# Attention and mixture-of-experts kernel: four more pairs of tiles by seven products, their preparation beside the first eight tiles

## The chip, the cores and the metric

One core of a Trainium2 chip runs the whole kernel. The metric is the device time of one launch in microseconds (us).

## What is computed

The input is x, 8192 tokens of 512 numbers (two batches of 4096). Each token is normalised, and three terms are added:

```python
xn = _layernorm(x, axis=-1)
x = x + _L0_attn_ref(xn, ...) + _L0_ffn_ref(xn, ...)
# attention: 32 heads of 16, linear, no softmax over tokens
qkv = relu(einsum('bnc,oc->bno', x, qkv_weight)); q, k, v = ...
vk = einsum('bnhe,bnhd->bhed', [v, 1], k)
y = (q . vk, divided by its last row) @ proj_weight.T + proj_bias
# ffn: encoder, router, two of eight experts for each token, decoder, layer norm
spikes = sigmoid(x @ enc_w + enc_b); cont = spikes @ s2c_w + s2c_b
probs = softmax(relu(cont @ r_w1 + r_b1) @ r_w2 + r_b2); topw, topi = top_k(probs, 2)
moe_out = sum of the two experts' outputs, weighted
dec = sigmoid(sigmoid(moe_out @ c2s_w + c2s_b) @ dec_w + dec_b), then layer norm
```

## The kernel before

The program runs four stages one after the other. `front` (line 292) handles 16 blocks of 512 tokens: layer norm, a transposition of x, the encoder and the router's logits. `keyvalue` (line 940) handles 64 tiles of 128 tokens: keys, values and the running sum of their outer products. Two more stages compute the experts and the decoder; the change does not touch them. Nearly every product is made of three matmuls on a high and a low part of each operand (`x_hi*w_hi + x_hi*w_lo + x_lo*w_hi`).

**Front.** TensorE transposes x in four chunks for each block into two banks bT used in turn (line 502). ScalarE copies a chunk to the high part `xs` (line 422), and, for the blocks in `IN_PAIRS`, a second time whole to `xt` (line 432). VectorE then subtracts to get the low part (lines 623 to 627); line 626 makes it wait for the `xt` copy as well. SyncE stores `xs` to `xs_scratch` and `xt` to `xf_scratch`. The encoder's matmuls (lines 111 to 113) of the next block wait for the low parts. `IN_PAIRS` holds 11 blocks: 1 to 7 and 10 to 13.

**Key and value, one tile at a time** (tiles 0 to `PAIR0`-1 = 15, and 60 to 63). TensorE order, from line 1177 on: 12 matmuls for K, 8 for the outer products of the tile before (`outer`, lines 1196 and 1197), whatever `beside` adds, 12 matmuls for V. For each result ScalarE writes the high part (`kh` line 1090, `v` line 1093) and VectorE the low part (`kl` line 1282, `v` line 1287). K and V use three banks in turn; a bank is free when VectorE has written the low part of what was in it (`free`, line 1160). `outer(n)` waits for both low parts of tile n. Tile 0's K and V are already computed at the end of `front`.

**Beside the single tiles** VectorE also works at:

- the dispatch of tokens to experts (`dispatch_dve`, line 838), a generator of 20 steps. Steps 1 to 10 choose the two experts, 11 to 16 are prefix sums over the tiles, 17 to 20 give places and indices (`idx_out`). VectorE takes two steps between the key and the value of a tile, at tiles 0 to 4 and 7 to 11. TensorE adds two counting matmuls at tiles 5 and 6.
- `weight_sums` (line 1297): the combinations ta to td of the weights. Four subtractions of 128x1024 at tiles 4 and 5 (lines 1302 to 1308), then a low part for each (line 1313) at tiles 7 to 10. These low parts count up the semaphore `wl_out`, to `W_WP` when td is done.

**Pairs** (tiles `PAIR0` = 16 to `PAIR1` = 60, pairs q = 8 to 29). K and V of two tiles take seven products of six matmuls (`pair`, line 1222; matmuls at lines 934 to 936) in place of eight (Strassen's scheme in Winograd's form). Products M1, M6, M7, M5, M2, M3, M4 run in this order, with the outer products between them. M6, M7, M5 and M3 need sums of whole x: `sums` (line 1327, four subtractions or additions of 128x256 on VectorE), then the high part on ScalarE (`high`, line 1104) and the low part on VectorE (`low`, line 1291). x comes as `xf` from `xf_scratch`, 0.5 MB a pair. These are prepared one pair ahead, except for the first pair, whose `sums` and `low` come after tile 15. TensorE's first pair begins with `pe.wait_ge(S["wl_out"], W_WP)` (line 1245), ahead of M1. A gpsimd queue sends 128 indirect DMAs of tokens (`scatter`, line 1026), from tile 13 on. `xf`, `part` and `ss` lie in memory that the dispatch used, so loads of the first two `xf`, and ScalarE's first copy of M1, wait for the indices (lines 997 and 1113).

**The spare bank bX** also serves the end of the first batch, beside pairs: transposition at tile 34, four projections by `wp` (`project_pe`, `project_act`, `project_dve`) at tiles 36, 37, 38, 39, a last step at 40 (`X_KS` = `CLOSE_AT` + 8). The projection at an odd tile follows the even one's directly on TensorE, and first waits until ScalarE and VectorE (line 821) have emptied the bank. `wp` is loaded at the stage's start and split at tiles 20 to 23.

Of the kernel before, what the change touches and what calls it, by code (L numbers as in the profile page):

```python
# [49 lines left out]

KV_ORDER = (14, 15, 8, 9, 10, 11, 12, 13, 1, 2, 3, 4, 5, 6, 7, 0)

PAIR0, PAIR1 = 16, 60
IN_PAIRS = sorted(KV_ORDER[PAIR0 // NT:PAIR1 // NT])


# [70 lines left out]
def place(nc):  # L127
# [64 lines left out]
        put("A", f"es{i}", [P, 2 * EH + 2], F32R)  # L192


    split("BbeC", "wp", [P, KC, DIM])
    for n in ("kh", "kl"):
        put("Bbe", n, [P, 2, DIM], F32R)
    put("Bbe", "v", [P, 2, KC, VROW], F32R)
    for n in "abcd":
        split("Bb", "t" + n, [P, 2, DIM])  # L200
    put("b", "ss", [P, 2, 4, 2, P], F32R)
    for i in range(4):
        put("b", f"part{i}", [P, DIM])
    for i in range(2):
        put("b", f"xf{i}", [P, KC, 2 * P])
    put("BbeC", "total", [P, KC, VW])
    put("BbeC", "mask", [P, HG, HD])
    for n in ("num", "numm"):
# [83 lines left out]
def front(nc, d, T, S, both):  # L292
    with ExitStack() as ctx:
# [126 lines left out]
        @block.scalar  # L420
        def _(act):
            def turn(i, c):
                act.wait_ge(S["turned"], i * KC + c + 1)
                if c == 0 and i >= 2:
                    act.wait_ge(S["enc_done"], (i - 1) * HC)
                    act.wait_ge(S[f"xs_stored{i % 2}"], 16 * (i // 2))
                act.activation(xs[i % 2][:, 0, c, :], bT[c % 2][:, :], ACT.Copy).then_inc(S["xh_out"], 1)
                if i in IN_PAIRS:
                    k = IN_PAIRS.index(i)
                    if c == 0:  # L430
                        wait(act, S["xt_stored"], 16 * (k - 1))
                    act.activation(T[f"xt{k % 2}"][:, c, :], bT[c % 2][:, :], ACT.Copy).then_inc(S["xt_out"], 1)

            def weights(n, c):
                act.activation(T[n + "_h"][:, c, :], T[n + "_raw"][:, c, :], ACT.Copy).then_inc(S["wh_out"], 1)

            def encode(i, m):
                n = i * HC + m
                act.wait_ge(S["enc_done"], n + 1)
                wait(act, S["spl_out"], n - 1)  # L440
                act.activation(T["sp_t"][:, m % 2, :], bE[m % 2][:, :], ACT.Tanh, bias=T["enc_b"][:, m:m + 1],  # L441
                               scale=0.5).then_inc(S["sp_out"], 1)
                act.wait_ge(S["sp_out"], n + 1)
                wait(act, S["s2c_done"], n - 2)
                act.activation(T["sph"][:, n % 3, :], T["sp_t"][:, m % 2, :], ACT.Copy).then_inc(S["sph_out"], 1)  # L445

            def content(i):
                act.wait_ge(S["s2c_done"], i * HC + HC)
                if i == 0:
                    act.wait_ge(S["prepared"], 9)  # L450
                wait(act, S["ctr_done"], i)
                wait(act, S["contl_out"], i)
                act.activation(T["cont"][:, :], bS[:, :], ACT.Identity, bias=T["s2c_b"], scale=0.5)\
                    .then_inc(S["cont_out"], 1)

            def router(i):
                act.wait_ge(S["rt1_done"], i + 1)
                wait(act, S["rhl_out"], i)
                act.activation(T["rh"][:, :], bR[:, :], ACT.Relu, bias=T["r_b1"]).then_inc(S["rh_out"], 1)

            for n in range(KC + 1):
                if n < KC:
                    act.wait_ge(S[f"w_in{n}"], 16)
                    weights("enc", n)
                if n:
                    turn(0, n - 1)
            act.wait_ge(S["s2c_in"], 16)
            act.activation(T["s2c"][:, :, 0:MOE], T["s2c_raw"][:, :, 0:MOE], ACT.Copy).then_inc(S["wh_out"], 1)
            act.wait_ge(S["cols_in"], 16)
            act.wait_ge(S["prepared"], 3)  # L470
            for i in range(NB):
                for m in range(HC):
                    encode(i, m)
                    if m == 1 and i:
                        content(i - 1)
                    if m == 3 and i:
                        router(i - 1)
                    if i == 0 and m == 3:
                        act.wait_ge(S["b_done"], 3)
                        act.activation(T["b1h"][:, :], bC[0:NJ, 0:P], ACT.Copy).then_inc(S["b1h_out"], 1)  # L480
                    if i + 1 < NB:
                        if i == 0 and m >= 4:
                            turn(1, m - 4)
                        elif i and m % 2:
                            turn(i + 1, m // 2)
                    if 1 <= i <= 8 and m == 6:
                        n, c = KV[i - 1]
                        act.wait_ge(S[n + "_in"], 16)
                        weights(n, c)
                    if i >= 8 and m == 4:  # L490
                        e = i - 8
                        raw1, raw2, es, es2 = expert(e)
                        act.wait_ge(S[f"e_in{e % 2}"], 32 * (e // 2) + 32)
                        wait(act, S[f"es_stored{e % 2}"], 48 * (e // 2))
                        act.activation(es[:, 0:EH], raw1[:, :], ACT.Copy).then_inc(S["esh_out"], 1)
                        act.activation(es2[:, :, 0:MOE], raw2[:, :, :], ACT.Copy).then_inc(S["esh_out"], 1)
            content(NB - 1)
            router(NB - 1)

        @block.tensor  # L500
        def _(pe):
            def turn(i, c):
                n = i * KC + c
                pe.wait_ge(S["norm_out"], i * NT + NT)
                wait(pe, S["xl_out"], n - 1)
                for t in range(NT):
                    k = pe.transpose(bT[c % 2][:, t * P:(t + 1) * P], x[i % 2][:, t, c * P:(c + 1) * P], ident[:, :])
                k.then_inc(S["turned"], 1)
# [88 lines left out]
        def _(dve):  # L597
# [24 lines left out]

            def turn(i, c):
                dve.wait_ge(S["xh_out"], i * KC + c + 1)
                if i in IN_PAIRS:
                    dve.wait_ge(S["xt_out"], IN_PAIRS.index(i) * KC + c + 1)
                dve.tensor_tensor(xs[i % 2][:, 1, c, :], bT[c % 2][:, :], f32(xs[i % 2][:, 0, c, :]), ALU.subtract)\  # L627
                    .then_inc(S["xl_out"], 1)

# [134 lines left out]

RANK_AT, CLOSE_AT = 5, TT // 2
SCATTER_AT = 13

W_T = KC + 1 + 2 * KC  # L770
W_WP = W_T + 4

T_AT, T_ORDER = 5, (3, 3, 4, 4)
W_DEC = W_WP + KC


# [163 lines left out]
def keyvalue(nc, d, T, S, both):  # L940
# [3 lines left out]
    with ExitStack() as ctx:  # L944
# [5 lines left out]
        part = [T[f"part{i}"] for i in range(4)]  # L950
        HALF = TT // 2

        X_RANK, X_CNT, X_TURN, X_M, X_KS = RANK_AT, RANK_AT + 1, CLOSE_AT + 2, CLOSE_AT + 4, CLOSE_AT + 8
        Q0, Q1 = PAIR0 // 2, PAIR1 // 2

        S2, S3, S1, S4 = range(4)
# [26 lines left out]
        def _(sp):  # L983
            for n, k, c in (("ta", 0, 0), ("tb", 1, 0), ("tc", 1, 2), ("td", 0, 2)):
                sp.dma_start(T[n + "_raw"][:, :, :], d["wkv"][k].rearrange("p (c n) -> p c n", c=KC)[:, c:c + 2, :])\
                    .then_inc(S["w_in3"], 16)
            sp.dma_start(T["wp_raw"][:, :, :], d["wqp"][1].rearrange("p (c n) -> p c n", c=KC)).then_inc(S["w_in0"], 16)
            for p in range(2, NB):
                if p - 2 < PAIR0 // NT:
                    sp.wait_ge(S["v_done"], (p - 2) * NT + NT)  # L990
# [2 lines left out]
                sp.dma_start(f32(xs[p % 2][:, :, :, :]), d["xs"][KV_ORDER[p]]).then_inc(S[f"xsb_in{p % 2}"], 16)  # L993
                if PAIR0 // NT <= p < PAIR1 // NT:
                    for q in (2 * p, 2 * p + 1):
                        if q < Q0 + 2:
                            sp.wait_ge(S["idx_out"], 2)
                        else:
                            sp.wait_ge(S["sl_out"], split_done(q - 2, S4))
                        sp.dma_start(xf[q % 2][:, :, :], d["xf"][KV_ORDER[p]][:, :, q % 2 * 2 * P:(q % 2 + 1) * 2 * P])\  # L1000
                            .then_inc(S[f"xf_in{q % 2}"], 16)
            for t in range(4):
# [11 lines left out]
        def _(pool):  # L1014
# [25 lines left out]
                scatter(2)  # L1040

            pool.wait_ge(S["idx_out"], 2)
            for n in range(SCATTER_AT, PAIR0):
                beside(n)
            for q in range(Q0, Q1):
                for u in (U3, K_EVEN, K_ODD):
                    pool.wait_ge(S["post_out"], sum_done(q, u))
# [11 lines left out]
        def _(act):  # L1059
            def beside(n):  # L1060
# [20 lines left out]
                    act.activation(T["wp_h"][:, c, :], T["wp_raw"][:, c, :], ACT.Copy).then_inc(S["wh_out"], 1)  # L1081
                if n == X_TURN:
                    turn_act(act, T, S, 0, bX)
                if X_M <= n < X_M + KC:
                    project_act(act, T, S, 1, 0, n - X_M, bX)
                if n == X_KS:
                    spread_act(act, T, S, 1, 0, bX)

# [20 lines left out]
            def pair(q):  # L1109
                n = 2 * q  # L1110
                act.wait_ge(S["mul_done"], product_done(q, M1))
                if q == Q0:
                    act.wait_ge(S["idx_out"], 2)
                else:
                    act.wait_ge(S["kl_out"], n - 1)
                act.activation(part[0][:, :], pair_bank(q, M1)[:, :], ACT.Copy).then_inc(S["m1_out"], 1)
                if q + 1 < Q1:
# [29 lines left out]

            for n in range(PAIR0):
                single(n)
            for s in range(4):  # L1150
                high(Q0, s)
            for q in range(Q0, Q1):
                pair(q)
            for n in range(PAIR1, TT):
# [4 lines left out]
        def _(pe):  # L1159
# [41 lines left out]
            def beside(n):  # L1201
# [10 lines left out]
                if n == X_TURN:  # L1212
                    pe.wait_ge(S["count_out"], 3)
                    turn_pe(pe, T, S, 0, bX)
                if X_M <= n < X_M + KC:
                    wait(pe, S["ml_out"], n - X_M)
                    project_pe(pe, T, S, 0, n - X_M, bX)
                if n == X_KS:
                    pe.wait_ge(S["ml_out"], KC)
                    spread_pe(pe, T, S, 0, bX)  # L1220
# [58 lines left out]
        def _(dve):  # L1279
# [36 lines left out]
            def beside(n):  # L1316
                if n == X_TURN:
                    turn_dve(dve, T, S, 0, bX)
                if 20 <= n < 20 + KC:
# [1 line left out]
                    dve.wait_ge(S["wh_out"], W_WP + c + 1)  # L1321
                    dve.tensor_tensor(T["wp_l"][:, c, :], T["wp_raw"][:, c, :], f32(T["wp_h"][:, c, :]), ALU.subtract)\
                        .then_inc(S["wl_out"], 1)
                if X_M <= n < X_M + KC:
                    project_dve(dve, T, S, 1, 0, n - X_M, bX)

            def sums(q):

# [57 lines left out]
            dispatch = dispatch_dve(dve, T, S)  # L1386
            for n in range(PAIR0):
                key(n, bank(n, 0)[:, :])
                if n < RANK_AT or X_CNT < n:
                    next(dispatch, None)  # L1390
                    next(dispatch, None)
                value(n, bank(n, 1)[:, :], n)
                weight_sums(n)
            sums(Q0)
            for s in range(4):
                low(Q0, s)
            for q in range(Q0, Q1):
                pair(q)
            key(PAIR1 - 1, part[2][:, :])
# [780 lines left out]
```

## Time and profile before

| | us |
|---|---|
| median of 3 runs | 1892.42 |
| lowest, highest | 1892.19, 1892.52 |
| profiled execution, its own time | 1892.0 |
| its span in the trace | 1890.3 |
| TensorE busy in the span | 1846.1 |
| VectorE busy | 1243.2 |
| ScalarE busy | 815.3 |
| GpSimd busy | 408.5 |

The stage `keyvalue` lies at about 491 to 890 us of the span; its single tiles end at 591, its pairs begin there. In the profile PE is TensorE's matmuls, PEld its weight loads, DVE VectorE, ACT ScalarE, POOL GpSimd, SP SyncE. Matmuls overlap: one takes 0.39 us but the next starts 0.23 us after it, so a product is timed from start to start.

### The profile page before, as it was taken

Reading aid. Unit: us, or ns where it says so; the run is one execution under the profiler, and the core shown is the slowest. Engines: PE = TensorE matmul, PEld = TensorE weight load, DVE = VectorE, ACT = ScalarE, POOL = GpSimd, SP = SyncE. Lnnn points to the kernel's source line nnn. Section 1 sums busy time; section 2 is a strip of 40 time slices with the busy share of each in tenths; the row PEclk is TensorE's granted clock in tenths of the full one; section 3 lists DMA queues with packets and bytes.
Section 4 is the critical chain, followed back from the end, with each engine's and each line's share of the span. In section 5 each row is a group of like instructions: output and inputs, shape, how many; then the busy total and the mean of one; then the engine's idle time right before and its main releaser. Section 6 shows DMA issues by size and latency. Waiting matters only on the chain. (4 is left out here: it accounts for less than half of the span.)

```text
span 1890.3 us, 25374 instructions
## 1 busy us (share of the span) xinstructions
PE 1846.1 (98%) x8792; PEld 1527.1 (81%) x8792; DVE 1243.2 (66%) x2344; ACT 815.3 (43%) x1407; POOL 408.5 (22%) x467
## 2 busy tenths in 40 slices
PE   7999999999999998999999999999999999999997
PEld 6888888888788887887788788888888888888886
DVE  6555565564565887883898755666666666666667
ACT  4555545555222443432787623333333333333333
POOL 2000000000003554540100142222222223333331
PEclk9999999999999999999999999999999999999999
DMA  6642424533313443432788522222222222222211
GB/s 226 241 192 111 195 95 179 203 140 131 121 57 142 151 150 136 151 137 68 208 249 276 158 85 72 95 94 95 94 94 95 94 95 79 81 92 84 95 51 67
DMA packets 105149, 244.70 MB, mean 129 GB/s; under 512 B 30576, under 2 KB 52928, under 8 KB 97472
## 3 DMA queue, kind: packets, MB, share of 16 engines
q1 hardware_dynamic: 96752, 234.53, 34.7%
q0 software_dynamic: 8272, 8.57, 1.6%
q8 instruction: 71, 1.16, 0.3%
q14 instruction: 54, 0.44, 0.1%
HBM read 160.47 MB, written 82.58 MB: 129 GB/s over the span
## 5 line engine op out<-in xcount | busy, mean ns | idle before, releaser
L639 DVE TENSOR_TENSOR spl<-sp_t,sph 128x512 fp32r<-128x512 f32 x128 | 88.6, 692 | 189.4 <-ACT sph L445 189.4
L111 PE MATMUL AB_E<-xs,enc_h 128*128 128x512 f32 x512 | 208.1, 406 | 3.4 <-DVE xs L627 3.4
L113 PE MATMUL AB_E<-xs,enc_h 128*128 128x512 f32 x512 | 200.6, 392 | 0.0
L112 PE MATMUL AB_E<-xs,enc_l 128*128 128x512 f32 x512 | 200.3, 391 | 0.0
L1898 PE MATMUL D_D<-dec_h,rateh 128*128 128x512 f32 x512 | 200.1, 391 | 0.0
L1899 PE MATMUL D_D<-dec_l,rateh 128*128 128x512 f32 x512 | 199.8, 390 | 0.0
L1900 PE MATMUL D_D<-dec_h,ratel 128*128 128x512 f32 x512 | 199.3, 389 | 0.0
L441 ACT ACTIVATE sp_t<-AB_E,cols 128x512 f32<-128x512 f32 x128 | 88.2, 689 | 208.1 <-PE AB_E L113 205.3
L1030 POOL DMA_INDIRECT slots_scratch<-ctok,idx x128 | 129.6, 1013 | 216.0 <-DVE part L1347 98.7
L1741 POOL DMA_INDIRECT ga<-eo_scratch,idx x64 | 66.4, 1037 | 485.3 <-DVE ratel L2004 466.2
L1797 ACT ACTIVATE rate<-D_Y,cols 128x512 f32<-128x512 f32 x128 | 87.9, 687 | 120.8 <-PE D_Y L1879 120.8
L2004 DVE TENSOR_TENSOR ratel<-rate,rateh 128x512 fp32r<-128x512 f32 x128 | 88.1, 688 | 63.6 <-ACT rateh L1805 63.6
L111 PEld LDWEIGHTS AB_E<-xs,enc_h 128*128 128x128 f32 x512 | 96.6, 189 | 27.2 <-DVE xs L627 9.9
L113 PEld LDWEIGHTS AB_E<-xs,enc_h 128*128 128x128 f32 x512 | 96.5, 188 | 21.1
L1898 PEld LDWEIGHTS D_D<-dec_h,rateh 128*128 128x128 f32 x512 | 96.1, 188 | 21.0
L1900 PEld LDWEIGHTS D_D<-dec_h,ratel 128*128 128x128 f32 x512 | 96.1, 188 | 20.9
L1899 PEld LDWEIGHTS D_D<-dec_l,rateh 128*128 128x128 f32 x512 | 96.1, 188 | 20.5
L112 PEld LDWEIGHTS AB_E<-xs,enc_l 128*128 128x128 f32 x512 | 96.9, 189 | 17.6
L1748 POOL TENSOR_TENSOR xd<-xd,bias 128x512 f32<-128x512 f32 x64 | 82.6, 1292 | 31.5 <-ACT q L1779 17.0
L390 POOL TENSOR_TENSOR ve<-mv,eps 128x4 f32<-128x4 f32 x15 | 3.0, 199 | 387.2 <-DVE mv L612 387.2
L1649 DVE SCALAR_TENSOR_TENSOR hidl<-C_H,hidh 128x512 fp32r<-128x512 f32 x117 | 80.1, 685 | 5.6 <-ACT hidh L1527 1.3
L1805 ACT ACTIVATE rateh<-rate 128x512 fp32r<-128x512 f32 x128 | 81.0, 633 | 4.1
(421 smaller groups left out, 4756.4 us busy)
## 6 DMA issues: line engine op xcount, KB each, us to landing
xs_scratch<-xs SPq DMA_DIRECT2D x16, 2048.0 KB, 8.1
xsd<-xs_scratch SPq DMA_DIRECT2D x15, 2048.0 KB, 7.9
xs<-xs_scratch SPq DMA_DIRECT2D x14, 2048.0 KB
wt<-ew_scratch SPq DMA_DIRECT2D x39, 513.0 KB, 3.8
xd<-in_x SPq DMA_DIRECT2D x16, 1024.0 KB, 5.4
out_y<-out SPq DMA_DIRECT2D x64, 256.0 KB, 2.0
x<-in_x SPq DMA_DIRECT2D x15, 1024.0 KB, 5.4
xf_scratch<-xt SPq DMA_DIRECT2D x11, 1024.0 KB, 10.1
```

The source lines that it names most:

```text
L111: pe.matmul(out, w_hi, x_hi, start=start, stop=False)
L112: pe.matmul(out, w_lo, x_hi, start=False, stop=False)
L113: return pe.matmul(out, w_hi, x_lo, start=False, stop=stop)
L441: act.activation(T["sp_t"][:, m % 2, :], bE[m % 2][:, :], ACT.Tanh, bias=T["enc_b"][:, m:m + 1], scale=0.5).then_inc(S["sp_out"], 1)
L639: dve.tensor_tensor(T["spl"][:, n % 3, :], T["sp_t"][:, m % 2, :], f32(T["sph"][:, n % 3, :]), ALU.subtract)\
L1030: pool.indirect_dma_start(d["slots"][:, :], bass.IndirectOffsetOnAxis(ap=T["idx2" if second else "idx1"][:, t:t + 1], axis=0), T["ctok"][: ...
L1748: pool.tensor_tensor(x[i % 3][:, t, :], x[i % 3][:, t, :], T["bias"][:, :], ALU.add).then_inc(S["xb_out"], 1)
L1797: act.activation(rate[:, k % 2, :], bY[:, :], ACT.Tanh, bias=T["c2s_b"][:, k:k + 1], scale=0.5)\
L1898: pe.matmul(bD[t][:, :], rateh[:, n % 3, o], T["dec_h"][:, k, :], start=(k == 0), stop=False)
L1899: pe.matmul(bD[t][:, :], rateh[:, n % 3, o], T["dec_l"][:, k, :], start=False, stop=False)
L1900: m = pe.matmul(bD[t][:, :], ratel[:, n % 3, o], T["dec_h"][:, k, :], start=False, stop=(k == HC - 1))
L2004: dve.tensor_tensor(ratel[:, n % 3, :], rate[:, k % 2, :], f32(rateh[:, n % 3, :]), ALU.subtract)\
```

## The change

`PAIR0` becomes 8: tiles 8 to 59 are 26 pairs, and `IN_PAIRS` holds 13 blocks, 1 to 13.

- Dispatch: 3, 3, 4, 0, 0, 4, 3, 3 steps at tiles 0 to 7 in place of two at a time. The counting matmuls move to tiles 3 and 4, the weight sums to tiles 1 and 2, their low parts to tiles 4 to 7.
- The first pair's `sums` come on VectorE after tile 6's value and low part of a weight, its `high` on ScalarE after tile 6, ahead of tile 7, and its `low` on VectorE inside tile 7, after the dispatch's last steps.
- In `front` the whole copy `xt` is made later by ScalarE (`keep`), after VectorE's low part. VectorE no longer waits for it, TensorE does, before it writes the bank again.
- The four projections are at tiles 36, 38, 40, 42, the last step at 44.
- `xf`, `ss` and two of the `part` buffers have memory of their own beside the dispatch; `wp` has none until later, and is loaded ahead of the third pair's `xf`, after the indices are done.

```diff
-PAIR0, PAIR1 = 16, 60
+PAIR0, PAIR1 = 8, 60
...
-    split("BbeC", "wp", [P, KC, DIM])
+    split("beC", "wp", [P, KC, DIM])
...
-    put("b", "ss", [P, 2, 4, 2, P], F32R)
+    put("Bb", "ss", [P, 2, 4, 2, P], F32R)
     for i in range(4):
-        put("b", f"part{i}", [P, DIM])
+        put("Bb" if i > 1 else "b", f"part{i}", [P, DIM])
     for i in range(2):
-        put("b", f"xf{i}", [P, KC, 2 * P])
+        put("Bb", f"xf{i}", [P, KC, 2 * P])
...
                 act.activation(xs[i % 2][:, 0, c, :], bT[c % 2][:, :], ACT.Copy).then_inc(S["xh_out"], 1)
+
+            def keep(i, c):
+
                 if i in IN_PAIRS:
                     k = IN_PAIRS.index(i)
+                    act.wait_ge(S["xl_out"], i * KC + c + 1)
                     if c == 0:
                         wait(act, S["xt_stored"], 16 * (k - 1))
                     act.activation(T[f"xt{k % 2}"][:, c, :], bT[c % 2][:, :], ACT.Copy).then_inc(S["xt_out"], 1)
...
                     encode(i, m)
+                    if m == 0 and i:
+                        keep(i, KC - 1)
+                    if i + 1 < NB:
+                        if i == 0 and m > 4:
+                            keep(1, m - 5)
+                        elif i and m in (2, 4, 6):
+                            keep(i + 1, m // 2 - 1)
...
                 wait(pe, S["xl_out"], n - 1)
+                wait(pe, S["xt_out"], sum(k // KC in IN_PAIRS for k in range(n - 1)))
...
                 dve.wait_ge(S["xh_out"], i * KC + c + 1)
-                if i in IN_PAIRS:
-                    dve.wait_ge(S["xt_out"], IN_PAIRS.index(i) * KC + c + 1)
...
-RANK_AT, CLOSE_AT = 5, TT // 2
-SCATTER_AT = 13
+RANK_AT, CLOSE_AT = 3, TT // 2
+SCATTER_AT = 8
+
+PLACE_STEPS = (3, 3, 4, 0, 0, 4, 3, 3)
...
-T_AT, T_ORDER = 5, (3, 3, 4, 4)
+T_AT, T_ORDER = 2, (3, 3, 4, 4)
...
-        X_RANK, X_CNT, X_TURN, X_M, X_KS = RANK_AT, RANK_AT + 1, CLOSE_AT + 2, CLOSE_AT + 4, CLOSE_AT + 8
+        X_RANK, X_CNT, X_TURN, X_KS = RANK_AT, RANK_AT + 1, CLOSE_AT + 2, CLOSE_AT + 12
+        X_M = range(CLOSE_AT + 4, X_KS, 2)
...
-            sp.dma_start(T["wp_raw"][:, :, :], d["wqp"][1].rearrange("p (c n) -> p c n", c=KC)).then_inc(S["w_in0"], 16)
...
                     for q in (2 * p, 2 * p + 1):
-                        if q < Q0 + 2:
+                        if q >= Q0 + 2:
+                            sp.wait_ge(S["sl_out"], split_done(q - 2, S4))
+                        if q == Q0 + 2:
                             sp.wait_ge(S["idx_out"], 2)
-                        else:
-                            sp.wait_ge(S["sl_out"], split_done(q - 2, S4))
+                            sp.dma_start(T["wp_raw"][:, :, :], d["wqp"][1].rearrange("p (c n) -> p c n", c=KC))\
+                                .then_inc(S["w_in0"], 16)
                         sp.dma_start(xf[q % 2][:, :, :], ...)
...
             pool.wait_ge(S["idx_out"], 2)
-            for n in range(SCATTER_AT, PAIR0):
-                beside(n)
...
                 act.wait_ge(S["mul_done"], product_done(q, M1))
-                if q == Q0:
-                    act.wait_ge(S["idx_out"], 2)
-                else:
+                if q > Q0:
                     act.wait_ge(S["kl_out"], n - 1)
...
             for n in range(PAIR0):
                 single(n)
-            for s in range(4):
-                high(Q0, s)
+                if n == PAIR0 - 2:
+                    for s in range(4):
+                        high(Q0, s)
...
-                if X_M <= n < X_M + KC:
-                    wait(pe, S["ml_out"], n - X_M)
-                    project_pe(pe, T, S, 0, n - X_M, bX)
+                if n in X_M:
+                    wait(pe, S["ml_out"], X_M.index(n))
+                    project_pe(pe, T, S, 0, X_M.index(n), bX)
...
             for n in range(PAIR0):
                 key(n, bank(n, 0)[:, :])
-                if n < RANK_AT or X_CNT < n:
+                for _ in range(PLACE_STEPS[n]):
                     next(dispatch, None)
-                    next(dispatch, None)
+                if n == PAIR0 - 1:
+                    for s in range(4):
+                        low(Q0, s)
                 value(n, bank(n, 1)[:, :], n)
                 weight_sums(n)
-            sums(Q0)
-            for s in range(4):
-                low(Q0, s)
+                if n == PAIR0 - 2:
+                    sums(Q0)
```

## Rows read from the trace of the kernel before

**Rows 1.** The page's first part: busy time, share of the span and instructions of each engine.

```profile
PE 1846.1 (98%) x8792; PEld 1527.1 (81%) x8792; DVE 1243.2 (66%) x2344; ACT 815.3 (43%) x1407; POOL 408.5 (22%) x467
```

**Rows 2.** Windows (start:end, length, busy PE, PEld, DVE, ACT, POOL, granted clock, DMA, GB/s).

```profile
495.60:587.40 91.80, 90.92 (x453) 77.01 (x453) 49.38 (x77) 21.53 (x34) 4.68 (x5) 1.00 0.29 109
626.30:718.00 91.70, 91.55 (x462) 76.78 (x461) 82.12 (x157) 38.65 (x80) 48.97 (x47) 1.00 0.43 154
591.40:598.00 6.60, 4.30 (x20) 3.23 (x19) 5.59 (x14) 2.94 (x7) 1.96 (x2) 1.00 0.85 310
724.30:727.70 3.40, 3.40 (x8) 2.75 (x9) 1.17 (x2) 0.60 (x1) 0.83 (x1) 0.50 0.05 19
```

**Rows 3.** Timeline (start, length, instruction) of ScalarE: copies of M1, two pairs running.

```profile
606.27 0.58 ACT L1116 ACTIVATE part<-AB_E 128x512 f32<-128x512 f32 x1
617.75 0.58 ACT L1116 ACTIVATE part<-AB_E 128x512 f32<-128x512 f32 x1
```

**Rows 4.** Timeline of VectorE, single tiles 10 and 11, with dispatch steps 17 to 20.

```profile
556.35 0.69 DVE L1282 SCALAR_TENSOR_TENSOR kl<-B_KV,kh 128x512 fp32r<-128x512 f32 x1 [0.83 <-ACT kh L1090]
...
559.23 0.68 DVE L906 TENSOR_TENSOR pos<-pos,sc 128x512 f32<-128x512 f32 x1
...
562.76 0.69 DVE L1282 SCALAR_TENSOR_TENSOR kl<-AB_E,kh 128x512 fp32r<-128x512 f32 x1 [0.27 <-ACT kh L1090]
563.37 0.68 DVE L910 TENSOR_TENSOR scr<-first,pos 128x512 f32<-128x512 f32 x1
...
564.92 0.69 DVE L910 TENSOR_TENSOR scr<-second,pos 128x512 f32<-128x512 f32 x1
```

**Rows 5.** Timeline of TensorE: projections at tiles 36 to 39, and the first pair's M6.

```profile
721.37 0.39 PE L113 MATMUL B_X<-wp_l,vth 128*128 128x512 f32 x1
724.23 0.78 PE L111 MATMUL B_X<-wp_h,vth 128*128 128x512 f32 x1 [2.48 <-DVE ml L821]
...
741.37 0.79 PE L111 MATMUL B_X<-wp_h,vth 128*128 128x512 f32 x1 [2.38 <-DVE ml L821]
...
595.14 0.47 PE L934 MATMUL AB_E<-tc_h,ss 128*128 128x512 f32 x1 [2.30 <-DVE ss L1294]
```

**Rows 6.** Timeline of TensorE in front: blocks 7 (in `IN_PAIRS`) and 8 (not), last chunk.

```profile
222.11 0.40 PE L113 MATMUL AB_E<-xs,enc_h 128*128 128x512 f32 x1
...
223.07 0.40 PE L112 MATMUL AB_E<-xs,enc_l 128*128 128x512 f32 x1
...
251.45 0.40 PE L113 MATMUL AB_E<-xs,enc_h 128*128 128x512 f32 x1
...
251.97 0.40 PE L112 MATMUL AB_E<-xs,enc_l 128*128 128x512 f32 x1
```

**Rows 7.** Timeline of VectorE: tile 0's value, then dispatch steps 3 and 4 in tile 1.

```profile
496.35 0.69 DVE L1287 SCALAR_TENSOR_TENSOR v<-AB_E,v 128x512 fp32r<-128x512 f32 x1
...
497.58 0.68 DVE L861 TENSOR_TENSOR prob<-scr,s 128x512 f32<-128x512 f32 x1
...
499.02 0.69 DVE L867 TENSOR_TENSOR scr<-prob,m 128x512 f32<-128x512 f32 x1
```

**Rows 8.** Timeline of TensorE: the first outer product of the stage.

```profile
497.19 0.36 PE L1196 MATMUL B_A<-v,kh 128*128 128x258 f32 x1 [0.88 <-DVE v L1287]
```

**Rows 9.** Timeline of VectorE and ScalarE: the first pair's sums, high and low parts.

```profile
592.75 0.41 DVE L1333 TENSOR_TENSOR xf<-xf 128x256 f32<-128x256 f32 x1
...
594.57 1.55 DVE L1294 TENSOR_TENSOR ss<-xf,ss 128x256 fp32r<-128x256 f32 x4
...
594.12 1.49 ACT L1107 ACTIVATE ss<-xf 128x256 fp32r<-128x256 f32 x4 [2.01 <-DVE xf L1337]
595.51 0.58 ACT L1116 ACTIVATE part<-B_KV 128x512 f32<-128x512 f32 x1
```

**Rows 10.** One source line of VectorE: the low part of td.

```profile
L1313 DVE TENSOR_TENSOR td_l<-td_raw,td_h x1: 1215/1215/1215, 561.3 to 561.3; 128x1024 fp32r<-128x1024 f32 x1
```

**Rows 11.** DMA issues: output<-input, queue, count, KB each, median us to landing.

```profile
wp_raw<-in_wqp SPq DMA_DIRECT2D x1, 1024.0 KB, 9.4
```

More of the change, by code:

```diff
@@ L1083, in beside @@
                     turn_act(act, T, S, 0, bX)
-                if X_M <= n < X_M + KC:
-                    project_act(act, T, S, 1, 0, n - X_M, bX)
+                if n in X_M:
+                    project_act(act, T, S, 1, 0, X_M.index(n), bX)
                 if n == X_KS:
@@ L1214, in beside @@
                     turn_pe(pe, T, S, 0, bX)
-                if X_M <= n < X_M + KC:
-                    wait(pe, S["ml_out"], n - X_M)
-                    project_pe(pe, T, S, 0, n - X_M, bX)
+                if n in X_M:
+                    wait(pe, S["ml_out"], X_M.index(n))
+                    project_pe(pe, T, S, 0, X_M.index(n), bX)
                 if n == X_KS:
@@ L1323, in beside @@
                         .then_inc(S["wl_out"], 1)
-                if X_M <= n < X_M + KC:
-                    project_dve(dve, T, S, 1, 0, n - X_M, bX)
+                if n in X_M:
+                    project_dve(dve, T, S, 1, 0, X_M.index(n), bX)
             def sums(q):
```

## The prediction

> **What bounds the kernel.** I read the page's shares first. TensorE is busy for 98% of the span and no other engine for more than 66% [rows 1]. So time is lost or won where TensorE has fewer matmuls or waits less; work of another engine counts only when it makes TensorE wait. Then I read the windows of the two kinds of tile in the key and value stage. Over single tiles VectorE is busy for 49.4 of 91.8 us, over pairs for 82.1 of 91.7, and TensorE is full in both, at a granted clock of 1.00 [rows 2]. A single tile thus leaves VectorE some 46% free, but that room is shared by the dispatch and the weight sums, which the change puts into eight tiles. The timeline of TensorE then gives the places where it stands, and that of VectorE the lengths from which the new places are worked out. The sum below is made against the profiled execution, 1892.0 us; the median of the runs is 0.4 us higher, and I add that at the end.
>
> **Part 1: four more pairs.** Two pairs follow each other at 617.75 - 606.27 = 11.48 us [rows 3], two single tiles take 2 x 6.41 = 12.82 [rows 4]. The difference is one product, six matmuls, 1.34 to 1.36 us. Four pairs win 4 x 1.35 = **5.4 us**. On the other engines a pair costs VectorE more than two tiles, but it keeps up: TensorE shows 91.55 of 91.70 busy over eight pairs [rows 2]. Each added pair loads 0.5 MB of `xf`, and front stores two more blocks of `xt`; SyncE issues these behind loads that it makes anyway, and TensorE needs none at once. I cost them at nothing, and price the cover below as a rival.
>
> **Part 2: the first pair's sums.** Before, M6 of the first pair waits 2.30 us idle for the low parts [rows 5]; start to start such a gap loses 0.15 more, since matmul ends overlap (724.23 - 721.37 - 0.23 = 2.63 where 2.48 is idle, in the same rows). The sums move ahead, so this wait goes: **2.5 us** won. What is late in its place is part 6.
>
> **Part 3: the spare bank once a pair.** At tiles 37 and 39 the projection waits 2.48 and 2.38 us for VectorE to empty the bank [rows 5]; with 0.15 each, 5.2 us. Behind the first, the granted clock is 0.50 for 3.4 us [rows 2], the level of 1.2 in place of 2.4 GHz; at half speed 3.4 us do 1.7 us of work, so 1.7 us are lost. The second is followed by the same (its matmul takes 0.79 us, as the first's 0.78, for 0.39 elsewhere [rows 5]). With one projection to a pair, 11.48 us lie between two uses of the bank, and ScalarE and VectorE need less than 2.9 of them. Won: 5.2 + 2 x 1.7 = **8.6 us**. The last step moves from tile 40 to 44 and waits for nothing new.
>
> **Part 4: the whole copy of x made later.** In a block of `IN_PAIRS` the encoder waits for VectorE's low part, which waits for a second ScalarE copy. From the matmul before to the one after the wait: 223.07 - 222.11 = 0.96 us, in a block without the copy 251.97 - 251.45 = 0.52 [rows 6]. The 0.44 us stand at 11 blocks: **4.8 us** won. Both ends: nothing, if ScalarE's new wait or the place of `keep` brings it back; and 5.4 if the waits take 0.49. I take 4.8, since blocks 8 and 9 show the path without the copy. The moved copies wait for a low part that VectorE made one to two encoder steps earlier, and behind them on ScalarE stands the next tanh only. TensorE's new wait asks for a copy made at least a full step before. The thirteen blocks' 52 copies are as long as before, so ScalarE, 43% busy [rows 1], has room.
>
> **Part 5: the first three tiles.** TensorE's first outer product already waits for tile 0's value: 0.88 us idle [rows 8]. The third dispatch step comes ahead of that value. Steps 3 and 4 start at 497.58 and 499.02, so a step of two operations takes 1.44 us [rows 7]. Loss: **1.4 us**. Then count from that outer product's start. TensorE: twelve matmuls take 2.72 (twice the product of part 1) and the eight outer ones 6.41 - 5.44 = 0.97, so it wants outer(2) at 0.97 + 4 x 2.72 + 0.97 = 12.8. VectorE: key of tile 1 to 0.4, three steps to 4.7, value to 5.3, ta and tb (1.2 each, the size of [rows 10]) to 7.7, key of tile 2 to 8.3, steps 7 to 10 (three of 1.44 and a short one, 0.4) to 13.0, value to 13.6, and 0.15 until TensorE starts. Loss: 13.7 - 12.8 = **0.9 us**. Tile 3 has no steps and absorbs tc and td.
>
> **Part 6: the last tiles before the pairs.** TensorE's first pair waits at its head for `wl_out` = `W_WP`, the low part of td. Before, that was done five tiles earlier. Now it is VectorE's last work in tile 7. Count from the end of K of tile 6:
>
> - VectorE starts the key at 0.8 (a ScalarE copy of 0.6 lies between), ends at 1.4. Steps 15 and 16 (1.44 for the two) to 2.9. Step 17: 559.23 - 556.35 - 0.61 = 2.27 [rows 4], to 5.1. Value to 5.8, tc's low part 1.2 [rows 10] to 7.0.
> - Sums of the first pair start at 7.0. The four high parts on ScalarE wait for them and stand ahead of tile 7's key: from the first sum to the next ScalarE copy 595.51 - 592.75 = 2.76 us [rows 9], so 9.8. The high part of key 7 ends at 10.4.
> - VectorE: key 7 to 11.0; step 18 (1.44) and 19 and 20, 564.92 - 563.37 = 1.55 each [rows 4], to 15.5; four low parts 1.4 [rows 9] to 16.9; value to 17.5; td's low part to 18.7; TensorE starts at 18.9.
> - TensorE has ended V of tile 7 at 0.97 + 2.72 + 2.72 + 0.97 + 2.72 = 10.1.
>
> It stands for **8.8 us**. Both ends: 2 (if tile 7's V and td alone were late) and 12 (if steps wait for ScalarE too); I take the worked value. The half clock after it: 1.7, as behind each gap of about 2.5 us at 724; the ends are 0 and 3.4, two such stretches. The 2.5 us gap at tile 1 I leave without one: M6's gap of 2.30 us had a clock of 1.00 throughout [rows 2], those of 2.38 and 2.48 did not; its price is 0 to 1.7. The Trainium skill, "TensorE: Matmul & The Clock Gate", Part 1, says that the windows in which activity is watched run freely and don't start with the kernel's work, so equal gaps may fall either way. By it the sum would be 1.7 higher in some launches; the trace fits it, with gaps that differ by 0.08 us and fell on both sides.
>
> **Sum.** Won 5.4 + 2.5 + 8.6 + 4.8 = 21.3. Lost 1.4 + 0.9 + 8.8 + 1.7 = 12.8. Net -8.5: 1892.0 - 8.5 = 1883.5, by the median 1883.9 us. The scatter on GpSimd starts some tiles earlier and ends earlier; TensorE waits for none of it.
>
> **Rivals.**
>
> A, the gap at the first pair is small. If VectorE's run of work hid itself (the low part of td done before M1), 8.8 + 1.7 come back: 1873.4. For it: single tiles leave VectorE 46% free [rows 2]. Against: the work of tiles 6 and 7 is a chain through ScalarE, and the semaphore is a counter that only td completes. Chance 0.07.
>
> B, no difference. More gaps among the eight tiles, each with its half clock: the gap at tile 1 and that at tile 2 bring 1.7 each, the big one 3.4 in place of 1.7, and part 4 wins nothing because ScalarE's copies are late in their new place. 1883.9 + 3.4 + 1.7 + 4.8 = 1893.8; with part of these, within 0.2% (3.8 us) of 1892.4, which is about what a measurement of this kernel can tell from no change. Chance 0.13.
>
> C, slower: a transfer that was hidden. SyncE's queue now holds `wp` and the third pair's `xf` behind the wait for the indices and the first pair's low parts. They are issued at 16.9 by the count of part 6. The third pair's sums are wanted by VectorE when the second pair begins, 18.9 + 11.5 = 30.4, so there are 13.5 us. 1 MB of `wp` took 9.4 us from issue beside other loads [rows 11]; with half of that again for `xf` 14.1 if nothing overlaps, so a loss of 0.6. It decides only if the two take over 13.5 + 12.3 = 26 us: then the run passes 1892.4 + 3.8, some 1897. For: 2 MB of `xs` and three more transfers are asked for in the same stretch, with a DMA share of 0.85 at the same place before [rows 2]. Against: 1.5 MB at the 310 GB/s of that row are 5 us. Chance 0.05.
>
> That the change doesn't do what it says (pairs not taken) can't be: the tiles are counted by constants.
>
> **Numbers.** My forecast has 0.75, with a range of its own of 1879 to 1888.5: the 8.8 by 2 either way, the clock 0 to 5.1, part 4 0 to 5.4. The range to hold 8 times in 10 adds a part of A and B: 1876 to 1889.5. Faster by over 0.2% (below 1888.6): the forecast and A, less the forecast's upper edge, 0.80; within 0.2%: 0.13; slower: C, and 0.02 from B with the big gap at its end of 12: 0.07.
>
> **What would show it.** In the profile after: VectorE's low part of `xs` no longer waits for `xt`, and the 11 waits of the encoder are gone; no wait for `ml` in `keyvalue` and a clock of 1.00 about tiles 36 to 42; the first outer product starts 1.4 us later behind K of tile 1; the first M1 of the pairs waits some 9 us for the low part of td, with a clock of 0.50 behind it; M6 behind it doesn't wait. I am wrong if that wait is under 6 or over 12 us, if the encoder's blocks stay at their old distance, or if a pair waits for `xf`.

## Result and profile after

The changed kernel takes 1887.61 us (median of 8 runs, 1886.68 to 1888.44), the kernel before 1892.61 in the same runs. The ratio is 0.9971, 95% interval 0.9960 to 0.9982: 5.5 us faster, between 3.4 and 7.6. The forecast was 8.5 us. The profiled execution took 1887.7 us, its span is 1885.6. One execution of one variant below (the bank at each tile) was slow, 3769.85 us, twice the others' time; no ratio contains it.

The page's first part, to set beside [rows 1]:

```profile
span 1885.6 us, 25440 instructions
PE 1839.2 (98%) x8768; PEld 1523.5 (81%) x8768; DVE 1269.7 (67%) x2404; ACT 827.7 (44%) x1435; POOL 411.1 (22%) x467
```

The 24 matmuls less are the four products. TensorE stays the bound. Now its waits (line waited at, what released it: us in all, times, longest):

```profile
PE AB_E L946 <- issue: 8.4, 1, 8.4
PE B_A L1207 <- DVE v L1298: 3.4, 3, 2.3
...
PE AB_E L111 <- DVE xs L637: 1.4, 3, 0.7
```

The wait for the projections' low part is gone from the list, and the encoder's waits for `xs` fell from 13 with 3.4 us to 3 with 1.4. That of the first pair has come in. It is put down to "issue", that is, to nothing that the profile shows; TensorE waits there for a count of `wl_out`, and the profile ties that to no instruction. The timelines of TensorE and, below, VectorE show what came last (start, length, idle before it):

```profile
492.14 0.51 PE L286 MATMUL B_KV<-wk_h,xs 128*128 128x512 f32 x1
494.97 0.36 PE L1207 MATMUL B_A<-v,kh 128*128 128x258 f32 x1 [2.32 <-DVE v L1298]
...
509.25 0.39 PE L286 MATMUL AB_E<-wk_h,xs 128*128 128x512 f32 x1
510.16 0.36 PE L1207 MATMUL B_A<-v,kh 128*128 128x258 f32 x1 [0.52 <-DVE v L1298]
...
539.86 0.39 PE L286 MATMUL AB_E<-wv_h,xs 128*128 128x512 f32 x1
548.65 0.77 PE L946 MATMUL AB_E<-wk_h,xs 128*128 128x512 f32 x1 [8.40 <-issue]
```

```profile
536.87 0.42 DVE L1344 TENSOR_TENSOR xf<-xf 128x256 f32<-128x256 f32 x1
...
540.24 0.69 DVE L1293 SCALAR_TENSOR_TENSOR kl<-B_KV,kh 128x512 fp32r<-128x512 f32 x1 [1.58 <-ACT kh L1102]
540.85 0.68 DVE L918 TENSOR_TENSOR pos<-pos,sc 128x512 f32<-128x512 f32 x1
...
545.39 1.42 DVE L1305 TENSOR_TENSOR ss<-xf,ss 128x256 fp32r<-128x256 f32 x4
546.74 0.68 DVE L1298 SCALAR_TENSOR_TENSOR v<-AB_E,v 128x512 fp32r<-128x512 f32 x1
547.34 1.21 DVE L1324 TENSOR_TENSOR td_l<-td_raw,td_h 128x1024 fp32r<-128x1024 f32 x1
```

td's low part ends at 548.55 and TensorE starts at 548.65. Ahead of it VectorE ran without a pause from the key at 540.24, and that key stood behind the four high parts on ScalarE:

```profile
538.23 1.49 ACT L1119 ACTIVATE ss<-xf 128x256 fp32r<-128x256 f32 x4 [2.82 <-DVE xf L1348]
539.63 0.58 ACT L1102 ACTIVATE kh<-B_KV 128x512 fp32r<-128x512 f32 x1
```

The windows (columns as in [rows 2]) show the granted clock:

```profile
492.40:495.00 2.60, 0.28 (x2) 0.06 (x1) 2.50 (x5) 0.60 (x1) 0.00 (x0) 1.00 0.95 358
495.80:499.20 3.40, 3.40 (x12) 2.75 (x11) 3.23 (x6) 0.00 (x0) 0.00 (x0) 0.50 0.06 25
548.70:553.80 5.10, 5.10 (x12) 4.04 (x13) 1.46 (x4) 0.60 (x1) 0.00 (x0) 0.50 0.72 280
718.00:745.00 27.00, 27.00 (x138) 23.04 (x137) 23.79 (x46) 10.64 (x22) 13.82 (x13) 1.00 0.47 168
```

About the projections (718 to 745) TensorE is busy throughout at a clock of 1.00; before, the same stretch of the span had 22.14 of 27.00 busy and a mean clock of 0.87. In exchange there is half clock for 3.4 us behind tile 1's gap and for 5.1 us of work behind the first pair's. (The half clock at 489.0 to 492.3 us, ahead of tile 1's gap, costs nothing: K of tile 1 runs in it, and TensorE waits for VectorE behind K anyway.)

In `front`, the same three matmuls as in [rows 6], at block 8, which is copied whole now:

```profile
251.49 0.39 PE L113 MATMUL AB_E<-xs,enc_h 128*128 128x512 f32 x1
251.72 0.39 PE L111 MATMUL AB_E<-xs,enc_h 128*128 128x512 f32 x1
251.95 0.39 PE L112 MATMUL AB_E<-xs,enc_l 128*128 128x512 f32 x1
```

The first and the last of the three start 0.46 us apart, where a block with the copy had 0.96.

**Where the time went.** I cut both spans at three instructions of TensorE: the encoder's first matmul in block 1, the first K matmul after `front`, and the first transposition of the expert stage.

| stretch | before | after | difference |
|---|---|---|---|
| start to block 1 | 44.04 | 44.98 | +0.94 |
| block 1 to the K of tile 1 | 447.70 | 443.09 | -4.61 |
| keys and values | 397.85 | 396.02 | -1.83 |
| experts to the end | 1000.69 | 1001.54 | +0.85 |
| span | 1890.28 | 1885.63 | -4.65 |

The second row is the later copy. The third is everything else that the change does. The first and the last are in code that the change leaves alone: block 1 starts between 43.9 and 45.3 us in the fourteen profiles of this study, and the half clock at the start of the expert stage lasts 3.4 us in three of them and 6.8 in eleven, behind gaps of nearly the same length (884.9 to 891.7 here, 891.5 to 895.0 before).

### The profile page after: what moved, and what is told of

Its sections match the earlier page's. It is cut to its first block and busy times, and to the rows that moved or that the text cites. A ratio compares the mean times of both kernels' runs of the same rounds, so it can differ in the third digit from the quotient of the medians.

```text
span 1885.6 us, 25440 instructions
## 1 busy us (share of the span) xinstructions
PE 1839.2 (98%) x8768; PEld 1523.5 (81%) x8768; DVE 1269.7 (67%) x2404; ACT 827.7 (44%) x1435; POOL 411.1 (22%) x467
## 3 DMA queue, kind: packets, MB, share of 16 engines
q0 software_dynamic: 8272, 8.57, 1.6%
## 5 line engine op out<-in xcount | busy, mean ns | idle before, releaser
L1358 DVE TENSOR_TENSOR part<-part,AB_E 128x512 f32<-128x512 f32 x121 | 81.1, 682 | 13.8 <-PE AB_E L948 9.2
```

## Experiments

Each kernel ran in rounds beside the kernel before: 4 to 6 executions each, 11 of the later copy undone and 12 of the bank at each tile. The last column but one is (ratio - 1) x 1893 us. Two kernels can be compared by their medians or by this column; where the two ways differ, both are given.

| kernel | median us | ratio (interval) | us against before | TensorE's gaps, tiles 0 to 11 |
|---|---|---|---|---|
| changed kernel, again | 1886.97 | 0.9971 (0.9959 to 0.9983) | -5.5 | 2.9; 0.7; 8.6 |
| later copy undone | 1892.64 | 1.0004 (0.9995 to 1.0013) | +0.8 | 4.1; 0.7; 8.6 |
| bank at each tile again | 1895.46 | 1.0014 (1.0005 to 1.0023) | +2.7 | 4.1; 0.7; 8.6 |
| pairs alone, both undone | 1900.74 | 1.0042 (1.0028 to 1.0056) | +8.0 | 4.1; 0.7; 8.6 |
| 22 pairs with the two parts | 1881.44 | 0.9943 (0.9931 to 0.9956) | -10.8 | 1.0 (2.5 at tile 16) |
| split wait | 1882.05 | 0.9941 (0.9928 to 0.9955) | -11.2 | 2.9; 0.7; 4.5 |
| early sums | 1882.86 | 0.9945 (0.9931 to 0.9959) | -10.4 | 4.1; 0.7; 4.2 |
| early sums, split wait | 1876.54 | 0.9914 (0.9898 to 0.9929) | -16.3 | 2.5; 0.7 |
| and steps 2, 4, 4 | 1877.20 | 0.9914 (0.9900 to 0.9927) | -16.3 | 1.1; 0.5; 3.0 |
| the same, again | 1878.33 | 0.9927 (0.9914 to 0.9941) | -13.8 | 1.2; 0.5; 3.0 |
| sums one tile later | 1877.57 | 0.9922 (0.9908 to 0.9935) | -14.8 | 0.4; 1.2; 2.5 |
| steps 2, 4, 4 only | 1885.82 | 0.9963 (0.9949 to 0.9977) | -7.0 | 0.4; 1.2; 1.6; 8.6 |

A gap is start to start less the pace of a matmul, 0.23 us; those from K of tile 1 on are given, in order of time, and gaps under 0.4 us are left out. That behind K of tile 1 reads 2.5 to 2.9 us where K ran at half clock and 4.1 where it ran at full clock and ended earlier; VectorE ends it at the same time in either case.

**The changed kernel again**, without an edit.

> The changed kernel again, beside its variants. Theory: 4.5 to 6 us under the kernel before; a gap of some 8.6 us at the first pair, and 2.6 us behind K of tile 1, each with a stretch of half clock. Rival (the gaps differ from launch to launch): another profile of it shows the gap at the first pair changed by over 1 us.

The ratio is the same, and the gap at the first pair is 8.57 us after 8.56. The gaps are made by the code's order.

**The later copy undone.** All lines of `keep` and both new waits as before:

```diff
-            def keep(i, c):
                 if i in IN_PAIRS:
                     k = IN_PAIRS.index(i)
-                    act.wait_ge(S["xl_out"], i * KC + c + 1)
...
+                if i in IN_PAIRS:
+                    dve.wait_ge(S["xt_out"], IN_PAIRS.index(i) * KC + c + 1)
```

> The changed kernel with the whole copy of x where it was before (VectorE waits for it). Theory (the later copy wins 0.42 us at each of now 13 blocks): 13 x 0.42 = 5.5 us over the changed kernel, its blocks 29.34 us apart in place of 28.90. Rival (the shorter front came with the other parts): within 1 us of the changed kernel.

5.7 us over the changed kernel (6.2 by the ratios). The theory holds, with 13 blocks. From block 1 to the K of tile 1 it takes 448.65 us, the changed kernel 443.1.

**The bank at each tile.**

```diff
-        X_M = range(CLOSE_AT + 4, X_KS, 2)
+        X_M = range(CLOSE_AT + 4, CLOSE_AT + 8)
```

> The changed kernel with the four projections at tiles 36, 37, 38, 39 again. Theory: two waits of 2.5 us for the low part of the product by wp come back, with a stretch of half clock (1.7 us) behind each: 7 to 8.6 us over the changed kernel, so some 2 us over the kernel before. Rival (half clock there had another cause): 5 us over the changed kernel, clock 1.00 behind the waits.

8.5 us over the changed kernel (8.1 by the ratios). TensorE's wait and one of the two stretches behind:

```profile
PE B_X L111 <- DVE ml L833: 4.9, 2, 2.5
```

```profile
744.90:748.20 3.30, 3.30 (x10) 2.53 (x9) 1.77 (x4) 0.60 (x1) 0.43 (x1) 0.50 0.97 412
```

So these two waits of 2.5 us cost 8.5 us: 5.2 of waiting, and twice 1.7 for two stretches of half clock of 3.4 us each (the other is at 727.8 to 731.2).

**The two parts without the pairs.** The kernel before with `keep`, its waits and the spaced `X_M` as in the change; what stays is

```diff
 PAIR0, PAIR1 = 16, 60
...
-        X_RANK, X_CNT, X_TURN, X_M, X_KS = RANK_AT, RANK_AT + 1, CLOSE_AT + 2, CLOSE_AT + 4, CLOSE_AT + 8
+        X_RANK, X_CNT, X_TURN, X_KS = RANK_AT, RANK_AT + 1, CLOSE_AT + 2, CLOSE_AT + 12
+        X_M = range(CLOSE_AT + 4, X_KS, 2)
```

> The kernel before, 22 pairs, with only the later copy and the bank used once a pair. Theory (these two won 4.8 + 8.6 us, and the four more pairs with their preparation lose more than they win): 13 us under the kernel before, 7 to 9 under the changed kernel. Rival (the pairs win, the two parts are small): 1 to 4 us under the kernel before, above the changed kernel.

It is 5.5 us faster than the changed kernel and 10.8 us (8.3 to 13.1) faster than the one before, where the theory had 7 to 9 and 13. Its profile has the two parts in full: 443.04 us from block 1 to the K of tile 1 (4.66 less than before) and 389.15 from there to the experts (8.70 less), 13.4 in all. Its profiled execution was the fastest of its five, 1879.06 us; why the median lies 2.4 us above it no trace shows.

**The pairs alone**, the changed kernel with both of the edits above (the copy's and the bank's):

```diff
+                if i in IN_PAIRS:
+                    dve.wait_ge(S["xt_out"], IN_PAIRS.index(i) * KC + c + 1)
...
+        X_M = range(CLOSE_AT + 4, CLOSE_AT + 8)
```

> The changed kernel with both other parts undone (the whole copy of x as before, the four projections at tiles 36 to 39): the 26 pairs and their preparation alone. Theory: the stage's count 5.4 + 2.5 - 1.5 - 0.7 - 8.6 and half clock of 1.7 + 2.6, so 7 us slower than the kernel before, less or more 1.5; two more blocks wait for the copy, 0.9 more: 6 to 9.5 us slower. Rival (the parts don't add up; pairs pay by themselves): between 3 faster and 3 slower.

It is 8.0 us slower than before (interval 5.3 to 10.6). So the part after which the change is named loses, and the two that go with it win more than the whole result. In the profile 7.92 us are lost between the K of tile 1 and the experts, and 0.90 in `front`, where two more blocks wait for the copy. The two parts measured alone do not add up to the whole: -10.8 and +8.0 make -2.8, where the change has -5.5. Of these 2.7 us, 0.9 are those two blocks, and 1.0, by the profiles, is half clock behind tile 1's gap, of which 5.5 us fell on work here and 3.4 in the changed kernel's profile; the rest is within the intervals. The pairs as such are not at fault: two follow each other at 620.95 - 609.47 = 11.48 us, as in [rows 3] (timeline of ScalarE after):

```profile
609.47 0.58 ACT L1126 ACTIVATE part<-AB_E 128x512 f32<-128x512 f32 x1
620.95 0.58 ACT L1126 ACTIVATE part<-AB_E 128x512 f32<-128x512 f32 x1
```

The loss is the preparation. The next edits take it apart.

**Split wait.** tc's low part is needed at M6 and td's at M4, so TensorE need not wait for td at the head:

```diff
-                if q == Q0:
-                    pe.wait_ge(S["wl_out"], W_WP)
                 multiply(M1, tile(0, 0), weight("wk", 0))
+                if q == Q0:
+                    pe.wait_ge(S["wl_out"], W_WP - 1)
...
+                if q == Q0:
+                    pe.wait_ge(S["wl_out"], W_WP)
                 multiply(M4, tile(1, 1), weight("td"))
```

(ScalarE's first copy of M1 waits for `idx_out` again, since `part` lies on the dispatch's memory.)

> The changed kernel; TensorE's first pair waits for the low part of tc ahead of M6 and of td ahead of M4 only, not at its head. Theory (two things are late, td's low part and, a little earlier, the first pair's low parts behind the dispatch's last steps): M1 starts at once, M6 waits for the low parts of x, from 10.1 + 1.4 to about 15.7 in the count of the prediction, a gap of 4 to 4.5 us in place of 8.6; 3 to 5 us under the changed kernel. Rival (the counter wait alone is the gap): no gap over 1 us, 10 us under the changed kernel.

The wait that is left is named now:

```profile
PE B_KV L946 <- DVE ss L1309: 4.4, 1, 4.4
```

The gap is 4.5 us from start to start, and the time 4.9 us under the changed kernel (5.7 by the ratios). Both halves of the chain were late, as the theory has it.

**Early sums.** The first two `xf` load at the stage's start, into memory that nobody else uses:

```diff
+            for q in (Q0, Q0 + 1):
+                sp.dma_start(xf[q % 2][:, :, :], ...).then_inc(S[f"xf_in{q % 2}"], 16)
...
-                if n == PAIR0 - 2:
+                if n == SUMS_AT:
...
-                if n == PAIR0 - 1:
+                if n == SUMS_AT + 1:
```

`SUMS_AT` is 3; the first condition is that of the high parts on ScalarE and of the sums on VectorE, the second that of the low parts.

> The changed kernel; the first two xf are loaded at the stage's start, the first pair's sums and high parts come at tile 3 and its low parts at tile 4; the wait at the head of the first pair stays. Theory (td's low part then ends at 0.8 + 0.6 + 4.5 + 0.6 + 1.2 + 0.15 = 7.9 us after K of tile 7, and TensorE needs it at 3.7): a gap of 4.2 us in place of 8.6, 4 to 6 us under the changed kernel. Rival (VectorE is merely full in the eight tiles, the order doesn't matter): the gap moves to tiles 4 to 7, time within 1.5 us of the changed kernel.

The gap is 4.20 us, as worked out, and the time 4.1 us under the changed kernel (4.9 by the ratios). VectorE does the same work in the same eight tiles; only the order is another. 

**Both together:**

> Both of the edits before together. Theory: no gap at the first pair, 8.6 us and 2.6 us of half clock won, 10 to 11.5 us under the changed kernel, near 1876.5. Rival (VectorE full): a gap of 3 us or more somewhere in tiles 4 to 11.

No gap is left at the first pair, and behind the half clock at tile 1 the clock stays at 1.00 to the end of the stage (windows):

```profile
494.70:498.00 3.30, 3.30 (x12) 2.71 (x11) 3.16 (x5) 0.00 (x0) 0.00 (x0) 0.50 0.99 353
498.10:873.50 375.40, 371.92 (x1869) 314.58 (x1867) 304.79 (x567) 141.05 (x280) 132.42 (x129) 1.00 0.36 129
```

1876.54 us is 10.4 us under the changed kernel, and 4.9 under the 22 pairs with the two parts (3.6 between the K of tile 1 and the experts, in the profiles): the four pairs pay once their preparation is hidden. It beats both kernels of this case.

**Steps 2, 4, 4, and the weight subtractions at tile 3, on top.**

```diff
-PLACE_STEPS = (3, 3, 4, 0, 0, 4, 3, 3)
+PLACE_STEPS = (2, 4, 4, 0, 0, 4, 3, 3)
...
-                if n == T_AT - 1:
+                if n == T_AT + 1:
...
-                if n == T_AT:
+                if n == T_AT + 1:
```

> The same, and dispatch steps 2, 4, 4 at tiles 0 to 2, all four weight subtractions at tile 3. Theory: the wait behind K of tile 1 goes back from 2.6 to 1.05 us without half clock behind it, that at tile 2 goes, 0.5 us appears at outer(1): 3 to 3.5 us under the kernel with both edits, near 1873. Rival (the half clock at tile 1 is that of the stage's start, and stays): 1 to 1.8 us under it.

A miss: 1877.20 us, no faster than without this edit, where 1873 was expected. The wait at tile 1 did go back to 1.05 us without half clock behind it, but a new gap of 3.0 us stood at outer(4), with half clock for 3.0 us of work behind it. VectorE's and ScalarE's timelines show it:

```profile
515.39 1.22 DVE L1329 TENSOR_TENSOR td_raw<-tc_raw,td_raw 128x1024 f32<-128x1024 f32 x1
516.54 0.42 DVE L1354 TENSOR_TENSOR xf<-xf 128x256 f32<-128x256 f32 x1
...
519.91 0.69 DVE L1303 SCALAR_TENSOR_TENSOR kl<-B_KV,kh 128x512 fp32r<-128x512 f32 x1 [1.58 <-ACT kh L1108]
```

```profile
517.91 1.49 ACT L1125 ACTIVATE ss<-xf 128x256 fp32r<-128x256 f32 x4 [1.45 <-DVE xf L1358]
519.31 0.57 ACT L1108 ACTIVATE kh<-B_KV 128x512 fp32r<-128x512 f32 x1
```

The key of tile 4 waits on ScalarE behind high parts that wait for sums, behind four subtractions: the pattern of tile 7 once more. **Sums one tile later** was to mend it:

```diff
-SUMS_AT = 3
+SUMS_AT = 4
```

> The third of the rearranged kernels with the first pair's sums at tile 4 and its low parts at tile 5 (one tile later). Theory (its 3.0 us gap is the key of tile 4 on ScalarE, which stands behind high parts that wait for the sums, behind four weight subtractions): no gap over 1.1 us between tile 0 and the end of the pairs, 4.7 us under it: 1872 to 1873. Rival (VectorE full): the gap moves to tiles 5 to 7, within 1.5 us of it.

**The kernel without that edit, again:**

> The third rearranged kernel once more, beside the one with the sums a tile later: 1876 to 1878, with its gap of 3.0 us at the outer products of tile 4.

The theory (1872 to 1873 us) missed and the rival's description fits: the gap moved on to outer(5), 2.5 us, and the time is the same within the intervals (this run came at 1878.33, 0.3 over its expected range, with its gap of 3.0 us again). VectorE's timeline with the sums one tile later:

```profile
522.41 0.43 DVE L1360 TENSOR_TENSOR xf<-xf 128x256 f32<-128x256 f32 x1
524.42 0.69 DVE L1303 SCALAR_TENSOR_TENSOR kl<-AB_E,kh 128x512 fp32r<-128x512 f32 x1 [1.58 <-ACT kh L1108]
525.03 2.86 DVE L903 TENSOR_TENSOR sc<-sc 128x512 f32<-128x512 f32 x4
527.92 1.43 DVE L1315 TENSOR_TENSOR ss<-xf,ss 128x256 fp32r<-128x256 f32 x4
529.27 0.68 DVE L1308 SCALAR_TENSOR_TENSOR v<-B_KV,v 128x512 fp32r<-128x512 f32 x1
```

Four prefix sums and the pair's low parts stand between that late key and the value. My theory had looked at the subtractions alone. The timelines of tiles 4, 5 and 7 have one thing in common: the key waits on ScalarE behind the high parts, in a tile where VectorE has much between key and value. Two pairs of runs bear it out: the early sums took the high parts out of tile 7, and the gap there fell from 8.6 to 4.2 us; and with the sums at tile 3 but the subtractions at tiles 1 and 2 (both together, above) no gap stood at outer(4). For tile 5 it is read from the timeline only.

**Steps 2, 4, 4 only**, in the changed kernel:

```diff
+PLACE_STEPS = (2, 4, 4, 0, 0, 4, 3, 3)
```

> The changed kernel with dispatch steps 2, 4, 4 in place of 3, 3, 4 at tiles 0 to 2, nothing else. Theory (a gap of 2.6 us at tile 1 brings half clock, one of 1.05 doesn't): gaps 1.05, 0.5 and about 1.8 us behind K of tiles 1, 2 and 3, clock 1.00 behind the first: 0 to 2 us under the changed kernel. Rival (half clock at tile 1 comes from the stage's start alone): no change of the clock, time within 0.5 us.

1.2 us under the changed kernel by the medians (1.5 by the ratios), and the two intervals overlap, so the time doesn't decide. The profile shows gaps of 0.4, 1.2 and 1.6 us in place of the expected 1.05, 0.5 and 1.8, since the half clock of the stage's start lasted 6.8 us here (487.0 to 493.7) and K of tile 1 ran in it to its end. Over all profiles, the half clock about tiles 0 and 1 sums to 6.8 us in each of the eight with three steps at tile 0, and in the six with two steps to 3.4 in four and 6.8 in two. So the kernels with the longer gap had 6.8 us in all their profiles, those with the short one in a third: neither theory is fully right. What it costs differs more: with two steps at most 0.5 us of it falls behind the gap's end, and the rest runs in K, ahead of a wait that hides it; with three steps 3.4 to 5.5 us fall behind the gap's end.

## Why the prediction was right

The time fell on the forecast's side, within its own range of 1879 to 1888.5 us, 3.0 to 3.7 us above its value. By the steps:

- **Part 1, four pairs, 5.4 us:** right. The pitch is 11.48 us after as before, 24 matmuls are gone.
- **Part 2, 2.5 us:** right; M6 doesn't wait after M1.
- **Part 3, 8.6 us:** right; 8.5 measured by undoing it (8.1 by the ratios), half clock included.
- **Part 4, 4.8 us:** right; 4.61 in the trace at 11 blocks, 5.7 by undoing it at 13.
- **Part 5, 1.4 and 0.9 us:** right. Counted from K of tile 1, the first outer product starts 6.90 us behind it, 5.45 before: 1.45 lost. The second gap is 0.7.
- **Part 6, 8.8 us:** right, 8.56. The chain through ScalarE's high parts and the count of `wl_out` are shown by the split wait and the early sums, each with the gap that the count gives (4.5 and 4.2).
- **What was mis-sized is the half clock.** "The half clock after it: 1.7" was 10.2 us at half, of which 5.1 fell on work: 2.6 lost (2.0 to 2.7 in the six profiles with this gap). And "the 2.5 us gap at tile 1 I leave without one" was wrong: 3.4 us at half followed, 1.7 lost. Half clock followed in all eight profiles with three steps there: in four it began 0.6 to 1.2 us behind the gap's end and held 3.4 us of work (1.7 lost), in four it began inside the gap and held 4.9 to 5.5 us of work (2.5 to 2.8 lost). My nearest row, the gap of 2.30 us without half clock, misled me. The Trainium skill ("TensorE: Matmul & The Clock Gate", Part 1) says that the windows in which activity is watched run freely. By that rule the sum would have been 1.7 higher in some launches, which was nearer; the profiles agree with it in that half clock begins now ahead of the gap's end, now behind it, but some loss came in all eight.

These two make 2.6 us. With them the stage's sum is 16.5 - 12.8 - 2.6 = 1.1 us won, where the trace has 1.83; 0.2 each less at tiles 2 and 7 are part of the rest; what the other 0.3 us are stays open. The other 1.8 us between forecast and profile are the two stretches outside the change, which differ from launch to launch.

Rival A (the big gap hides itself) was refuted by the trace. Rival B was right in one of its four terms: the 1.7 at tile 1 came; tile 2's gap of 0.7 us had none, the big gap's half clock was 2.6 in place of 3.4, and part 4 won as forecast. Rival C did not come: VectorE does not stand ahead of the third pair's sums (564.62 us in its timeline; that `xf` was issued at 547.23), and `wp` landed 4.8 us after its issue (9.4 before, [rows 11]).

## What to carry to other kernels

A step moved forward to hide a wait must be followed through every in-order queue that it enters: here four ScalarE copies ahead of a key cost more than the 2.5 us wait that they removed, though VectorE had 27% of its time free between 488.0 and 540.1 us (37.86 us busy of 52.10). Where several results count up one semaphore, wait for each just ahead of the first use, or the last of them delays the first user. And try the parts of a change alone: here two small ones won 10.8 us, and hid that the one it is named after lost 8.

## What the runs showed of the hardware

Short waits of TensorE can cost more than their length: two of 2.5 us cost 8.5 us, and the 8.6 us one was followed by 5.1 us of work at a granted clock of 0.50 (3.9 to 5.5 in its six profiles). It isn't so for each: behind the 2.30 us wait at tile 16 the clock stayed at 1.00 in both profiles that have it. The same two gaps at the start of the expert stage (2.2 and 1.6 us) were followed by 3.4 us of half clock in three profiles and 6.8 in eleven. 3.4 us at half clock are 1.7 us of work, so time differences of 1 to 2 us between single profiles of this kernel say nothing by themselves.
